# Four heads' attention: score products issued one step ahead, maxima tiles placed singly among them

## The edit

On TensorE, the scores of round 0, step 0 are issued ahead of the loop. A step is then: one maxima tile of the next round; the first pair of scores of step k+1 (in the last step `turn_max` instead); a second tile; in step 0 of rounds 1 to 3 the small attention of the round before; the value products of step k; a third tile; the denominators of step k; the second pair of scores of step k+1 (in the last step both pairs of the next round's step 0); the remaining two or three tiles. `weigh(q, 3)` now ends round q and no longer follows the next round's first scores, and `project` of tiles 0 and 1 is no longer placed ahead of the last `weigh`. ScalarE makes both copies of the round before in step 0, and VectorE does the denominators of the round before ahead of the tiles of step 0.

```diff
@@ -626,8 +626,9 @@
                 for q in range(NQ):
                     for k in range(TT):
                         exps(q, k)
-                        if q > 0 and k < 2:
-                            context(q - 1, k)
+                        if q > 0 and k == 0:
+                            context(q - 1, 0)
+                            context(q - 1, 1)
                     if q < NQ - 1:
                         maxima(q + 1)
                 context(NQ - 1, 0)
@@ -798,8 +799,9 @@
                 def sa_wait(i):
                     pe.wait_ge(sa_free, b * SA_N + (i + 1))
 
-                def ahead(q, k):
-                    for m in range(q * QD * TT + sum(AHEAD[:k]), q * QD * TT + sum(AHEAD[:k + 1])):
+                def ahead(q, k, first, count):
+                    for i in range(first, min(first + count, AHEAD[k])):
+                        m = q * QD * TT + sum(AHEAD[:k]) + i
                         sa_wait(SA_A + m)
                         tp_wait(TP_M + q - 1 + R)
                         max_scores(m, m % R)
@@ -812,9 +814,8 @@
                             i = pe.transpose(ringA16[QW:KW, m * P:(m + 1) * P], mneg[:, m, :], ident16[:, :])
                     i.then_inc(tp_full, 1)
 
-                def scores(q, k):
-                    tp_wait(TP_M + q + R)
-                    for i in range(2):
+                def scores(q, k, i):
+                        tp_wait(TP_M + q + R)
                         pe.wait_ge(sb_free, b * SB_N + (2 * (q * TT + k) + i + 1))
                         for j in range(2):
                             h = q * QD + 2 * i + j
@@ -825,7 +826,7 @@
                 def column(bank, j):
                     return ringO[j * HD:(j + 1) * HD, bank, :]
 
-                def weigh(q, k):
+                def weigh(q, k, extra=None):
                     s = q * TT + k
                     pe.wait_ge(sb_free, b * SB_N + (2 * s + 2 + R))
                     if k == 0 and q > 0:
@@ -835,6 +836,8 @@
                         h = q * QD + j
                         pe.matmul(column(0, j), vf[:, k, h * HD:(h + 1) * HD], pe_exp[:, s % SLOTS, j, :],
                                   start=(k == 0), stop=(k == TT - 1))
+                    if extra is not None:
+                        ahead(*extra, 2, 1)
                     for j in range(QD):
                         e = pe.matmul(column(1, j), den_sum[:, k // (TT - 1), :], pe_exp[:, s % SLOTS, j, :],
                                       start=(k == 0), stop=(k == TT - 1))
@@ -852,19 +855,32 @@
                 pe.wait_ge(s_v, b + 1)
                 turn_max(0)
                 pe.wait_ge(s_ost, b * TT + R)
+                scores(0, 0, 0)
+                scores(0, 0, 1)
                 for q in range(NQ):
                     for k in range(TT):
-                        scores(q, k)
-                        if q < NQ - 1:
-                            ahead(q + 1, k)
+                        more = (q + 1, k) if q < NQ - 1 else None
+                        if more:
+                            ahead(*more, 0, 1)
+                        if k < TT - 1:
+                            scores(q, k + 1, 0)
+                        elif more:
+                            turn_max(q + 1)
+                        if more:
+                            ahead(*more, 1, 1)
                         if k == 0 and q > 0:
-                            weigh(q - 1, TT - 1)
-                        if k == 1 and q > 0:
                             weigh_dca(q - 1)
-                        if k > 0:
-                            weigh(q, k - 1)
-                    if q < NQ - 1:
-                        turn_max(q + 1)
+                        if k < TT - 1:
+                            weigh(q, k, more)
+                        else:
+                            weigh(q, k)
+                        if k < TT - 1:
+                            scores(q, k + 1, 1)
+                        elif more:
+                            scores(q + 1, 0, 0)
+                            scores(q + 1, 0, 1)
+                        if more:
+                            ahead(*more, 3, 3)
 
                 def project(tiles, heads):
                     for tt in tiles:
@@ -880,10 +896,8 @@
                         if heads[-1] == KT - 1:
                             i.then_inc((sa_full, sb_full)[tt // R], 1)
 
-                project((0, 1), (0, 1))
-                weigh(NQ - 1, TT - 1)
-                project((2, 3), (0, 1))
                 weigh_dca(NQ - 1)
+                project((0, 1, 2, 3), (0, 1))
                 project((0, 1, 2, 3), (2,))
                 project((0, 1, 2, 3), (3,))
                 for tt in range(TT):
@@ -1243,10 +1257,10 @@
 
                 for q in range(NQ):
                     for k in range(TT):
+                        if k == 0 and q > 0:
+                            denominators(q - 1)
                         if q < NQ - 1:
                             ahead(q + 1, k)
-                        if k == 0 and q > 0:
-                            denominators(q - 1)
                 denominators(NQ - 1)
 
                 dve.wait_ge(s_x, b * 16 + 16)
```

## The program it belongs to

```python
y_dca, y_main = y[:, -16:, :], y[:, :-16, :]
q = _ln((x @ Wq + bq).reshape(b, 512, 16, 32), qn_w, qn_b)
...
def _attn(q, k, v):
    s = jnp.einsum('bhqd,bhkd->bhqk', q, k) * SCALE
    p = jax.nn.softmax(s, axis=-1)
    return jnp.einsum('bhqk,bhkd->bhqd', p, v)
ctx = _attn(qT, k, v) + _attn(qT, k_dca, v_dca)   # after the transposes
return ctx @ Wo + bo
...
x = x + tanh(g_xattn) * xattn(layernorm(x), ctx_1024)
x = x + tanh(g_ffn) * ffn(layernorm(x))           # dequantized 4-bit weights, tanh gelu
```

## Baseline

| | |
|---|---|
| median of three runs | 2052.24 us (2049.24 to 2052.58) |
| the profiled execution | 2058.27 us, its span 2056.5 us |
| PE busy | 1724.4 us (84%) |
| DVE busy | 766.5 us (37%) |
| ACT busy | 677.6 us (33%) |
| POOL busy | 239.2 us (12%) |
| first batch's attention | about 289 to 422 us of the span; the other three follow in the same form |

### Profiler output for the unedited kernel

The page is one execution under the profiler, slowest core; times in us unless marked ns, Lnnn a source line. Parts: engine busy times, 40 slices in busy tenths (PEclk is TensorE's granted clock), DMA queues, the critical chain, the costliest instruction groups (busy, mean ns, idle before and its releaser), DMA issues.

```text
span 2056.5 us, 24653 instructions
## 1 busy us (share of the span) xinstructions
PE 1724.4 (84%) x8088; PEld 734.5 (36%) x8088; DVE 766.5 (37%) x1416; ACT 677.6 (33%) x880; POOL 239.2 (12%) x194
## 2 busy tenths in 40 slices
PE   1543767879999877879999877889999888799998
PEld 1322322234444421234444321234444321244443
DVE  4999743342351234332351234331441243301101
ACT  2995343322223223322223233331223232322222
POOL 1000000121111100211111100111111101111111
PEclk8555857889999987889999986889999976899999
DMA  7784100012233220012232220022233220023332
GB/s 238 261 270 150 39 1 1 1 52 87 62 93 95 77 102 1 1 62 77 77 93 92 77 89 1 1 75 78 63 95 105 64 75 1 0 87 93 106 107 87
DMA packets 82406, 161.18 MB, mean 78 GB/s; under 512 B 13729, under 2 KB 32673, under 8 KB 82305
## 3 DMA queue, kind: packets, MB, share of 16 engines
q1 hardware_dynamic: 82304, 159.84, 24.3%
HBM read 130.45 MB, written 29.36 MB: 78 GB/s over the span
## 4 chain that ended last, share of the span: by engine, by line
PE 63%; issue 23%; DVE 8%; ACT 3%; POOL 2%; DVEq 1%; POOLq 1%; ACTq 0%; PEldq 0%
PE ringB L909 25%; PE ringO L919 6%; PE ringT L919 6%; PE ringO L836 4%; DVE pmx L1207 4%; PE ringO L839 4%; PE ringA L788 3%; PE ringA L758 2%; PE ringA L772 2%; PE ringB L821 2%; PE ringT L821 1%; ACT qkT L606 1%; PE ringA L731 1%; POOL ihl L460 1%; PE ringO L847 1%
## 5 line engine op out<-in xcount | busy, mean ns | idle before, releaser
L909 PE MATMUL ringB<-xT,wgu 128*128 128x512 f16 x3072 | 692.2, 382 | 3.5 <-ACT xT L644 3.5
L909 PEld LDWEIGHTS ringB<-xT,wgu 128*128 128x128 f16 x3072 | 302.3, 99 | 371.8 <-issue 14.7
L1297 DVE SCALAR_TENSOR_TENSOR it<-ringB,mu,gl 128x512 f32<-128x512 f32 x128 | 96.1, 751 | 797.0 <-PE ringB L909 796.2
L460 POOL TENSOR_TENSOR ihl<-it,ihl 128x512 f16<-128x512 f32 x128 | 159.6, 1247 | 1010.6 <-ACT ihl L663 1010.6
L1207 DVE TENSOR_REDUCE pmx<-ringA 128x32 f32<-128x512 f32 x256 | 167.0, 687 | 212.7 <-PE ringA L788 206.5
L659 ACT ACTIVATE gl<-ringB,dg 128x512 f32<-128x512 f32 x128 | 88.0, 687 | 406.5 <-PE ringB L909 406.3
L663 ACT ACTIVATE ihl<-it 128x512 f16<-128x512 f32 x128 | 80.6, 630 | 332.3 <-DVE it L1297 332.3
L919 PE MATMUL ringO<-wdn,ihl 128*128 128x512 f16 x768 | 186.7, 379 | 0.4 <-POOL ihl L460 0.4
L919 PE MATMUL ringT<-wdn,ihl 128*128 128x512 f16 x768 | 186.6, 379 | 0.0
L788 PE MATMUL ringA<-qkT 96*128 96x512 f16 x256 | 117.5, 484 | 78.4 <-DVE pmx L1207 78.3
L615 ACT ACTIVATE pe_exp<-ringB,exp_scale 128x1024 f32<-128x1024 f32 x64 | 71.2, 1113 | 165.3 <-PE ringB L821 165.2
(11 more groups left out here) (188 smaller groups left out, 1593.4 us busy)
## 6 DMA issues: line engine op xcount, KB each, us to landing
wgu<-wscratch SPq DMA_DIRECT2D x128, 512.0 KB, 3.9
wdn<-wscratch SPq DMA_DIRECT2D x128, 256.0 KB, 2.7
wscratch<-xnT SPq DMA_DIRECT2D x32, 512.0 KB, 3.0
wscratch<-xnT SPq DMA_DIRECT2D x32, 256.0 KB, 2.2
pe_exp<-L_ffn_gate_W_packed_dram SPq DMA_DIRECT2D x32, 128.0 KB, 2.7
pe_exp<-n_L_ffn_up_W_packed_dram SPq DMA_DIRECT2D x32, 128.0 KB, 2.8
xn<-in_x_dram SPq DMA_DIRECT2D x4, 1024.0 KB, 5.1
x_sb<-in_x_dram SPq DMA_DIRECT2D x4, 1024.0 KB, 5.4
```

Of the source, the lines that this page charges most:

```text
L460: pool.tensor_tensor(ihl[:, n, 1, :], it[:, n, :], ihl[:, n, 0, :], ALU.subtract).then_inc(s_il, 1)
L909: i = pe.matmul(ringB[:, m, :], w[:, wl, m, k, :], xT[:, xl, k, :], start=(k == 0 and e == 0), stop=(k == KT - 1 and e == 2))
L1297: dve.scalar_tensor_tensor(it[:, n, :], ringB[:, 1, :], mu[:, bass.ds(c, 1)], gl[:, n, :], ALU.mult, ALU.mult).then_inc(s_it, 1)
```

## Timing with the edit

The edit saved 4.1% of the run time.

The changed kernel takes 1967.7 us (1963.68 to 1969.43), where the kernel before took 2051.06 us beside it (median of four); the ratio to before is 0.9591, 95% interval [0.9574, 0.9609].

The account below looks back on a forecast made before the run. TensorE, through its work and waits, was taken to bound the attention. Per batch 4 us from waits plus 10 from clock less 3 in the last round gave 11, 44 in four, shaded to 32: 2020 us, range 1975 to 2050.

Parts of the forecast that it names:

- What bounds the attention: Attention: TensorE sets the pace; a 34 us round holds 26.5 us of PE, 14.15 DVE and 11.44 ACT work.
- The old waits go and new ones come, with 4 us a batch to gain: TensorE's attention waits: most of 22.9 us a batch goes, some 18 to 19 us of new waits come.
- The new waits that were named: Attention, per batch: turned maxima 1.8 us three times, context copy about 4, paired tiles about 4, last-round exponentials about 5.
- The clock rises to 0.80, worth 10 us a batch: First three rounds: clock from 0.70 to about 0.80, taking 77 us of PE work to about 67.
- The last round loses 3 us of clock: Last round of each batch: its 0.95 clock falls with its new gaps, costing 3 us.
- The shading from 44 to 32 us: Whole kernel: the 44 us gain in four batches cut to 32, the clock being the least certain term.
- The way to a slower kernel: New gaps hold clock near 0.70, last round drops to 0.75: 4 us gained, 8 lost per batch, about 2068 us; slower 0.11.
- Hiding the copy of the maxima and spreading the tiles: Attention: copy hidden behind the round's last weighing and tiles spread, together removing most of 22.9 us of waits a batch.

## Afterwards

### Why the prediction was wrong

**The cause.** The kernel went from 2051 to 1967.7 us because TensorE's clock now is at full speed for nearly all of the attention. In the second and third of the four rounds of the first batch the granted clock went from 0.70 to 1.00, and over a whole batch from 0.76 to 0.78 up to 0.92 to 0.96. TensorE does the same matmuls in 344.8 us of busy time instead of 427.5 over the four batches, while its idle time only fell from 88.1 to 84.1 us.

Two parts of the change raise the clock, each by itself. The maxima tiles, each of which waits for VectorE, were put singly between dense matmuls in the old kernel, with scores, weighings and the order of ScalarE and VectorE as they were: this took 1959.7 us, ratio 0.9546 [0.9528, 0.9563], with 358.0 us busy. The rest of the change, with the tiles left in runs, took 2006.7 us, ratio 0.978 [0.9739, 0.9822], with 366.7 us busy. The gains don't add: 95 and 48 us alone, 84 us together. In a middle round of the kernel before, the clock fell three times: behind the 2.0 us gap at the round's start, behind the gap of 2.3 to 3.0 us ahead of a tile, and behind the run of six tiles. With the tiles put singly only the first of these falls was left. With the rest of the change and the tiles in runs, only one behind the last run was left in three batches of four. With both, five of the eight middle rounds had none.

The Trainium skill has this pattern in "TensorE: Matmul & The Clock Gate", under "A second HAM failure mode: psum-queue depth-cycling": short idles between matmul groups, as TensorE cycles through PSUM banks, make the clock swing between its two levels. By that rule, the trace agrees: in the kernel before, behind six tiles with idles of only 0.57 and 0.21 us between them, eight weighing matmuls took 1.94 us instead of 1.07.

**What bounds the attention: right.** It was said that TensorE sets the pace, with VectorE and ScalarE far from full. A round holds 14.1 us of VectorE and 11.6 us of ScalarE work after the change and nearly the same before, and its length, which went from 34.3 to 24.0 us, followed TensorE.

**The old waits go and new ones come, with 4 us a batch to gain: right in kind, too high in size.** The new waits that were named were all there in the first batch: for the maxima behind the last tile 1.73 us, three times, against an estimate of 1.8; for tiles 5.1 against 4; for context copies 5.2 against 4; for exponentials 4.6 against 5. But idle time fell by 1.0 us a batch (4.0 in four). The named waits came to 20.1 us and not 18.4, and one was put at nothing: the copied maxima are still waited for, 3.0 us a batch, 2.0 of them at the start of the batch's first round, which the change leaves as it was. The other way, a wait of 1.6 us ahead of an output product went, which wasn't counted.

**The clock rises to 0.80, worth 10 us a batch: this step failed.** The clock was seen as the larger term and its direction was right. Its size was taken by judgement, from no row, and was the term that was mis-sized: in the first batch the busy time of the first three rounds fell from 81.0 us (108.01 less the 27.01 of last round and tail) to 55.8 us (85.32 less 29.57), 25 us and not 10. The clock there went to 0.90 in the first round and to 1.00, wholly the upper of its two levels, in the next two. The forecast counted 77 us of this work; it left out 4 us, as it stopped ahead of the third round's last weighing, which is too little to matter. The trace of the kernel before had shown the upper level's worth: eight weighing matmuls take 1.94 us at one level and 1.06 at the other, and the last 35 us of the attention, without tiles, ran at 0.95. A range for the clock should have reached 1.00.

**The last round loses 3 us of clock: right.** Counted from behind the last weighing of the third round, its busy time with the tail went from 27.0 to 29.6 us, and the clock ahead of the tail from 1.00 to 0.91, with gaps of 0.7 to 1.2 us ahead of each weighing.

**The shading from 44 to 32 us: wrong way.** It cut the gain for doubt about the clock, where the doubt lay on the side of more. The way to a slower kernel, that the new gaps hold the clock near 0.70, didn't come about. Even with the tiles of the changed kernel in one run again the clocks were 0.83 and 0.78 in the middle rounds of the first batch and 0.93 or 0.94 over each of the others, and the kernel took 2006.7 us.

**Hiding the copy of the maxima and spreading the tiles, taken as one step.** The forecast didn't price the two apart, and they don't add. Against the tiles put singly alone, the whole change is busy 13.2 us less over four batches (clocks of 0.92 to 0.96 against 0.90 to 0.93) but idle 24.6 us more (84.1 against 59.5), and the kernel is about 8 us slower. The last round may be part of that: with it and the tail back in the old order the kernel took 1965.0 us, ratio 0.956 [0.9532, 0.9588], not told apart from the whole change by the timing, though idle time fell by 10.6 us.

**Open.** How much idle time, in what pattern, brings the clock down isn't settled. Nor is what the gap of 2.3 to 3.0 us ahead of a tile costs by itself: it was gone in every variant but the one that multiplies each tile twice, and no run took away this gap alone. With the tiles of one step in a run straight ahead of the 1.7 us wait the kernel took 1998.3 us, with runs in the other two steps 2005.6 us, and with all of them 2006.7 us; the losses don't add.

### What to carry to other kernels

Where TensorE alternates between dense matmuls and a run of products that each wait for another engine, spread the waiting ones singly among the dense ones: here that alone gave 4.5% of the kernel's time, 69.5 us from a clock that fell less often and 28.6 us from idle time. When a trace shows the same matmul at two durations, price the lower clock in full, from the rows at either level, and let the forecast reach to the upper level. Do such a change by itself first: the reordering gained 48 us with the tiles in runs, but cost 8 us once they stood singly.

### What the runs showed of the hardware

- What stands ahead of a gap counts for the clock, and not only the gap. At the end of a round the changed kernel waits 1.7 to 2.0 us for the turned maxima, twelve times a launch. With the tiles ahead of it put singly, the matmuls behind it ran at the lower clock three times of twelve; with six tiles in a run ahead of it, with idles of 0.57 and 0.21 us, twelve times of twelve. With only that run put back, TensorE was idle 1.3 us more over the four batches than in the changed kernel, and busy 28.6 us more.
- A single gap of 2.0 us in dense work was still enough in most cases: in the old order with the tiles put singly, the clock fell within 2 us behind it in eleven rounds of twelve, and not at all in one.
- Work added to TensorE made the kernel no slower: with 192 more products, at least 42 us at full clock, the clock of the attention rose from 0.76 to 0.78 up to 0.82 to 0.86, and the ratio was 0.9975 [0.9951, 0.9998]. The "TensorE: Matmul & The Clock Gate" page of the Trainium skill says, under "Part 1: The HAM clock gate", that the state follows how busy TensorE has been recently; the rise with the added work agrees with that.
- The mean clock of a whole profile doesn't order kernels. It was 0.918 for the changed kernel and 0.951 for the slower one with tiles in runs. The set-up ahead of the attention, which is the same code, was granted 0.8, 0.5, 0.5 and 0.5 in the first four slices of the one profile and 0.9 or more in those of the other, and the attention began at 290.3 and 290.5 us all the same. Clock by slices of the kernel after and of the one with the tiles in runs:

```profile
PEclk8555859989999989989999989899999989899999
```

```profile
PEclk9999858889999989989999989989999999899999
```
